# Steps of a batch in cross attention at new places, ranks one batch later, expert weights two batches ahead

### Which function is being tuned?

```
q1, q2 = halves of each head of q;  k1, k2 = halves of each head of k
a1, a2 = softmax(q1 k1 * s), softmax(q2 k2 * s)
attn   = (a1 - lam * a2) @ v * 0.8;  x = layernorm(x + attn @ Wo + b)
scores = x @ gate_w.T                 # 8 experts, two best, with weights
out[t] = sum over its 2 experts of  w * (silu(x W1) * (x W3)) W2
```

### What does the change do?

Three things change in `cross`; nothing in the arithmetic does.

1. The places of the steps: out1 from 5 to 7, heads from 9 to 11, proj from 11 to 13, row0 from 14 to 15, out0 from 17 to 18, turn from 19 to 22; the places of their readers follow, row1's reader moves from 3 to 4, the aggregation from 13 to 15 and the norm's last operation from 18 to 20.
2. The ranks of a group come at place 5 of the following batch instead of place 21, and VectorE reads them at places 5 and 6 of that batch. The wait for that read stands before out1 instead of before score.
3. GpSimd prepares the expert weights of batch c + 2 instead of c.

```diff
-STEP_AT = {"score": (0, -2), "row1": (3, 0), "out1": (5, -1), "heads": (9, -1), "proj": (11, -1),
-           "row0": (14, 1), "out0": (17, 0), "turn": (19, -1)}
-READ_AT = {"score": (1, -2), "row1": (3, 0), "out1": (6, -1), "heads": (10, -1), "proj": (12, -1),
-           "row0": (15, 1), "out0": (18, 0), "turn": (20, -1)}
-RANK_AT = 21
+STEP_AT = {"score": (0, -2), "row1": (3, 0), "out1": (7, -1), "heads": (11, -1), "proj": (13, -1),
+           "row0": (15, 1), "out0": (18, 0), "turn": (22, -1)}
+READ_AT = {"score": (1, -2), "row1": (4, 0), "out1": (8, -1), "heads": (12, -1), "proj": (14, -1),
+           "row0": (16, 1), "out0": (19, 0), "turn": (23, -1)}
+AGGREGATE_AT, NORMALISE_AT = 15, 20
+RANK_AT = 5
-AGGREGATE_AT, NORMALISE_AT = 13, 18
...
-                    if on(c):
-                        split_weights(c)
+                    if on(c + 2):
+                        split_weights(c + 2)
...
-                    elif at == 22:
+                    elif at == PARTS + 5:
                         wait(dve, rank_full, n + 1)
...
-                    elif at == 23:
+                    elif at == PARTS + 6:
                         after(23)
...
                     elif name in ("out0", "out1"):
                         h = int(name[-1])
+                        n = ended_group(c - 2)
+                        if name == "out1" and n is not None:
+                            wait(pe, rank_read, n + 1)
...
-                        for n, (lo, hi) in enumerate(ROUTE_GROUPS):
-                            if hi + 1 <= c - 1:
-                                seen = n + 1
-                                wait(pe, rank_read, seen)
...
-                    wait(pe, read["turn"], min(hi + 1, B))
-                    wait(pe, read["score"], hi)
+                    wait(pe, read["row1"], min(hi + 3, B))
+                    wait(pe, read["score"], min(hi + 1, B))
...
-                        n = ended_group(c - 1)
+                        n = ended_group(c - 2)
                         if e == RANK_AT and n is not None:
                             rank(n)
```

More of the change, by code:

```diff
@@ L680 @@
 CROSS_SCALE = 1.0 / (DH // 2) ** 0.5
-STEP_AT = {"score": (0, -2), "row1": (3, 0), "out1": (5, -1), "heads": (9, -1), "proj": (11, -1),
-           "row0": (14, 1), "out0": (17, 0), "turn": (19, -1)}
-READ_AT = {"score": (1, -2), "row1": (3, 0), "out1": (6, -1), "heads": (10, -1), "proj": (12, -1),
-           "row0": (15, 1), "out0": (18, 0), "turn": (20, -1)}
-RANK_AT = 21
+STEP_AT = {"score": (0, -2), "row1": (3, 0), "out1": (7, -1), "heads": (11, -1), "proj": (13, -1),
+           "row0": (15, 1), "out0": (18, 0), "turn": (22, -1)}
+READ_AT = {"score": (1, -2), "row1": (4, 0), "out1": (8, -1), "heads": (12, -1), "proj": (14, -1),
+           "row0": (16, 1), "out0": (19, 0), "turn": (23, -1)}
+EVACUATE_AT = ((14, 0), (2, -1))
+AGGREGATE_AT, NORMALISE_AT = 15, 20
+RANK_AT = 5
 ROUTE_GROUPS = ((0, 8), (8, 16), (16, 24), (24, 28), (28, 30), (30, 32))
@@ L688 @@
 ROUTE_OPS = 26
-EVACUATE_AT = ((14, 0), (2, -1))
-AGGREGATE_AT, NORMALISE_AT = 13, 18
 def ended_group(c):
@@ L1133, in route @@
                             tt(pos[:, i, 0:size], place[:, 0:size], onehot[:, i, 0:size], ALU.mult).then_inc(route_ops, 1)
-                    elif at == PARTS + 1:
+                    elif at == PARTS + 7:
                         after(25)
                         reduce(slot[:, :, 0:size], pos[:, :, 0:size], AX.X, ALU.add).then_inc(route_ops, 1)
-                    elif at == PARTS + 2:
+                    elif at == PARTS + 8:
                         after(26)
```

### What did one profiled run look like?

One profiled execution on the slowest core, in us unless ns is written; L12 is line 12 of the kernel. 1 busy time (PEld: TensorE's weight loads), 2 busy tenths in 40 slices (PEclk: granted clock), 3 DMA queues, 4 the chain that ended last, 5 costly groups with the idle time before them and its releaser, 6 DMA issues. The chain is left out here.

```text
span 1893.9 us, 46582 instructions
## 1 busy us (share of the span) xinstructions
PE 1637.0 (86%) x17724; PEld 1241.4 (66%) x17724; DVE 1172.8 (62%) x2648; ACT 914.4 (48%) x2168; POOL 754.2 (40%) x928
## 2 busy tenths in 40 slices
PE   3899999993799999988999998649999999999950
PEld 2566666662466666666666665438888888888840
DVE  4566666653688788888788888434444444444424
ACT  1344444442366666666566566424444444444423
POOL 5333344423255555775587567711111111111106
PEclk9999999996699898999899899869999999999985
DMA  6666666632444444544455444446666666556637
GB/s 168 181 181 177 182 177 187 181 94 66 101 123 131 121 130 104 172 141 122 133 151 145 133 122 145 148 161 234 234 235 234 234 232 226 224 225 223 225 102 188
DMA packets 204149, 317.11 MB, mean 167 GB/s; under 512 B 60600, under 2 KB 170840, under 8 KB 203928
## 3 DMA queue, kind: packets, MB, share of 16 engines
q1 hardware_dynamic: 188280, 247.16, 43.5%
q0 software_dynamic: 15648, 66.97, 9.7%
HBM read 225.84 MB, written 87.89 MB: 166 GB/s over the span
## 5 line engine op out<-in xcount | busy, mean ns | idle before, releaser
L1150 DVE TENSOR_REDUCE cross_mx<-cross_bank_max 112x2 f32<-112x750 f32 x512 | 466.7, 933 | 132.0 <-PE cross_bank_max L1232 127.2
L980 ACT ACTIVATE cross_probs<-cross_bank_score 125x448 f32<-125x448 f32 x768 | 410.2, 543 | 259.0 <-PE cross_bank_score L1222 257.8
L1540 PE MATMUL experts_bank_h<-experts_x_hi,w 128*128 128x256 f16 x2240 | 371.8, 273 | 1.4 <-DVE experts_x_lo L1461 1.4
L1540 PE MATMUL experts_bank_h<-experts_x_lo,w 128*128 128x256 f16 x1120 | 305.9, 273 | 0.0
L1222 PE MATMUL cross_bank_score<-cross_qst,cross_kst 97*125 97x448 f16 x768 | 295.1, 386 | 1.6 <-issue 0.8
L1498 DVE TENSOR_TENSOR experts_hid<-experts_bank_h,experts_gated 128x256 f32<-128x256 f32 x280 | 118.6, 424 | 283.9 <-ACT experts_gated L1437 283.8
L1232 PE MATMUL cross_bank_max<-cross_kst,cross_qst 96*112 96x375 f16 x1024 | 266.1, 343 | 32.6 <-DMA cross_val<-cross_v 30.2
L1411 POOL DMA_INDIRECT y<-experts_y,experts_dest_i x70 | 67.3, 962 | 508.3 <-ACT experts_y L1449 497.7
L1540 PEld LDWEIGHTS experts_bank_h<-experts_x_hi,w 128*128 128x128 f16 x2240 | 219.5, 98 | 27.2 <-DVE experts_x_lo L1461 1.8
L1246 PE MATMUL cross_bank_out<-cross_probs,cross_val 125*32 125x112 f32 x6144 | 209.8, 272 | 0.1
L1437 ACT ACTIVATE experts_gated<-experts_bank_h 128x256 f32<-128x256 f32 x280 | 107.5, 384 | 188.4 <-PE experts_bank_h L1540 184.0
(11 more groups left out here) (216 smaller groups left out, 2772.9 us busy)
## 6 DMA issues: line engine op xcount, KB each, us to landing
w<-w_halves SPq DMA_DIRECT2D x35, 3072.0 KB, 11.9
cross_ew<-in_experts POOLq DMA_DIRECT2D x32, 768.0 KB
w_halves<-cross_ew_half POOLq DMA_DIRECT2D x32, 768.0 KB
cross_kst<-cross_k SPq DMA_DIRECT2D x96, 187.5 KB
cross_v<-front_v SPq DMA_DIRECT2D x24, 531.2 KB
cross_val<-cross_v SPq DMA_DIRECT2D x32, 398.4 KB
front_src<-in_ctx_t SPq DMA_DIRECT2D x24, 500.0 KB, 8.5
experts_rows<-routed SPq DMA_DIRECT2D x35, 260.0 KB, 6.1
```

Of the source, the lines that this page charges most:

```text
L980: nc.scalar.activation(probs[:, e % PROBS], bank_score[e % 2][0:SC, 0:4 * T], ACT.Exp, scale=CROSS_SCALE).then_inc(probs_ready, 1)
L1150: nc.vector.tensor_reduce(mx[:, b % nb, 2 * n:2 * n + 2], bank_max[n % 2][0:T, :, 0:S], AX.X, ALU.max).then_inc(max_read, 1)
L1540: last = nc.tensor.matmul(bank_h[f % 4][:, mat * BLOCK:(mat + 1) * BLOCK], w13(p, wh, mat, k, f), xt[:, p, k], start=n == 0, stop=n == len ...
```

### What were the times without the change?

| | |
|---|---|
| median of three runs | 1888.92 us |
| the profiled execution | 1895.68 us |
| its span (first to last instruction) | 1893.9 us |
| PE busy | 1637.0 us (86%) |
| PE weight load busy | 1241.4 us (66%) |
| DVE busy | 1172.8 us (62%) |
| ACT busy | 914.4 us (48%) |
| POOL busy | 754.2 us (40%) |
| mean granted TensorE clock | 0.933 |

### What happened to the run time?

Run time went down by 1.1%.

The kernel after takes **1872.55 us** (median of 4, 1870.12 to 1875.2) where before takes 1891.95 (median of 4): ratio 0.989, interval 0.985 to 0.994. That is 19.4 us or 1.1% less, clear of no change.

The account below looks back on a forecast made before the run. TensorE sets the pace in cross, held back by the turn's wait and the low clock. Terms -41.0 + 31.2 + 6.9 + 2 + 3 - 16.5 - 8.1 = -22.5 us, from 1888.9, give 1866 us (range 1832 to 1887).

Parts of the forecast that it names:

- The turn's wait: At turn, TensorE's wait for VectorE's product of out0 goes entirely: -41.0 us over 30 batches.
- Row0's wait: At row0, a new wait for projection's reader, 1.04 us in each of 30 batches: +31.2 us.
- Rival (b): Row0 does not wait, VectorE's order at place 14 being misread or VectorE running ahead: 1835 us, chance 0.12.
- Score: At score, one place after turn is read, a longer wait: +6.9 us for 30 batches at 0.23.
- Heads: At heads, the distance to out1's reader stays the same, in places of the same pattern: nothing.
- SyncE's row: The row of half 0 (L839) has less time until the next batch's first scores: +2 us.
- Rival (d): SyncE's row lands late and holds the first scores in every batch: up to 1926 us, chance 0.10.
- GpSimd on heads: GpSimd's L915 lengthens L1030 at out1, where heads waits: +3 us, between 0 and 24.
- Rival (c): GpSimd falls on heads in half of the batches or more: 1876 us, chance 0.10.
- The clock: Low clock gone in the first eight batches, half gone in routing-group stretches and at the end: -16.5 us.
- Rival (a): Short stalls at heads, row0 and score still lower the clock, 16.5 us not gained: 1883 us, chance 0.18.
- Weights: At the end of cross, the last batch's statistics no longer wait behind GpSimd's split: -8.1 us.

Follow-up runs that it names:

- Experiment 5: Kernel before with GpSimd's subtraction L915 made a copy of one operand (output wrong): 1870.75 us, ratio 0.989.
- experiment 3: Kernel after with VectorE reading proj before the reduction of place 14 instead of behind it: 1857.89 us, ratio 0.982.
- experiment 1: Kernel before with only the expert weights prepared two batches ahead: 1888.33 us, ratio 0.997.
- experiment 2: Kernel after with all steps back at their old places, ranks (at 4) in the following batch and weights two ahead kept: 1882.78 us, ratio 0.994.
- Experiment 12: Kernel of experiment 2 with the turn alone moved, to 21 (its read 22): 1840.82 us, ratio 0.972.
- experiment 11: Kernel before with the turn alone one place later, at 20 (its read 21): 1862.43 us, ratio 0.984.
- experiment 4: Kernel of experiment 3 with out1 also normalised before the reduction of place 8: 1865.25 us, ratio 0.985.
- experiment 8: Kernel after with heads, projection and row0 one place later (12, 14, 16), their reads and the aggregation too: 1867.05 us, ratio 0.987.
- experiment 9: Kernel after with the edits of experiment 3 and experiment 8 together: 1862.2 us, ratio 0.982.
- experiment 6: Kernel after with row0 alone one place later, at 16 (its read 17): 1868.31 us, ratio 0.988.
- experiment 10: Kernel of experiment 9 with GpSimd's subtraction L915 made a copy of one operand (output wrong): 1848.68 us, ratio 0.977.

### Why was the prediction right, and where it was not?

The time was forecast at 1866 us; 1872.55 lies in its range and in the forecast case's own range. By the forecast's own line of 1870 us it counts as the same and not as faster, to which it had given 0.40 and 0.50.

- **The turn's wait** (-41.0): right. No line of it is left. The forecast saw that the stall is 1.78 us in the eleven batches where L915 holds L1030 and 0.96 in the undisturbed ones, but counted this as part of the wait and did not ask what a collision costs through the clock. Experiment 5 shows that the collision makes the difference: with L1030 at 0.41 us the stall is 1.20.
- **Row0's wait** (+31.2): right in mechanism and size, 1.01 us of path a batch for 1.04; the list counts 25.5, 0.85 a batch, since it has only the time in which TensorE is idle. Rival (b) is out.
- **Score** (+6.9): right; 0.25 us up to the step in the undisturbed batch (1.33 less 1.08) where 0.23 was forecast, 0.31 up to the scores behind it (976.73 less 975.02 is 1.71, and 991.95 less 990.55 is 1.40).
- **Heads** (nothing): the step that failed. Its own wait stayed (10.3 to 9.4 us; it would have been a nothing), but behind it stand maxima now, and these meet a VectorE busy with heads' operations: 0.34 us a batch. I compared the step's distance to its reader, not what follows the step. With 0.13 for projection and out1, which take longer right behind weigh (0.95 against 0.86 us and 0.48 against 0.44 to the next scores), the undisturbed batch was forecast at 20.6 to 21.1 us and took 21.50. The terms of one undisturbed batch are -1.03 + 1.01 + 0.34 + 0.31 + 0.13 = +0.76, measured +0.78.
- **SyncE's row** (+2): it lands after 1.6, 3.0 and 5.5 us (least, middle, most); one wait of 0.5. Rival (d) did not happen.
- **GpSimd on heads** (+3): L1030 of out1 takes 0.31 us in seven of the first eight batches, L1040 of out0 0.69, the latter hidden. Heads' wait did not grow. Rival (c) is out. L915 costs L1030 0.81 us (experiment 5's rows of before), L925 0.55 (experiment 3). So the Trainium skill's rule ("SBUF — State Buffer", "Who interferes with whom"), that a VectorE instruction with two SBUF inputs is blocked by any GpSimd instruction that reads SBUF, agrees with the subtraction, the addition and the cast. It is too wide for the multiplication L909: beside it L1030 took 0.18 us when it began 1.07 us behind L909's start. But the forecast took from this one row that L909 never holds L1030, and that is too much: in its first 0.64 us it does, as the last section shows.
- **The clock** (-16.5): right in sign, half of the size. 71.7 us at the low level went to none, which is 27 us at the forecast's 0.37 and 32 at the 0.45 that neighbouring batches show. The batches of routing groups kept the clock too; I had given them half. Rival (a), that short stalls are enough, is out: stalls of 0.85 us in each batch and 25.5 in sum leave the clock at 1.00 in the kernel after. In other arrangements single falls did come behind short stalls (last section).
- **Weights** (-8.1): the gap is gone, by 8.05 us. From the loop's last reduction to the end of the last scatter it is only 5.4 us less (1196.4 to 1243.8 before, 1175.4 to 1217.4 after), since the steps' later places bring the last statistics 2.7 us later after it.
- **The ranks** (0): experiments 1 and 2 differ by 5.5 us with intervals that overlap; nothing shown.

The sum came out near because errors cancel: 14 us more at heads, projection and out1 (0.47 x 30), 16 less for the clock (32 for 16.5), 5 less for the row and GpSimd, 3 more at the end. From -22.5 that makes -26 or so, and the spans differ by 25.7. In other words, and with the clock's price of 0.45 an estimate: the clock gave 32 us and the end 5, and all else in the moved steps together cost some 12, where the forecast had 16.5, 8 and a cost of 2. That the time came out within 7 us of the forecast is in part luck: the mis-sized clock hid the cost at heads.

The forecast saw that the change swapped one reader's wait for another; it did not ask what the turn would be worth without the swap. Experiment 12 keeps the turn's move, with one place less, and drops the other moved steps, and it is 32 us faster. Row0 one place closer to projection's reader, and heads in front of maxima, cost about what the turn's move gave in the batches that had no collision. Out1, out0 and the readers that moved with them were not tried one by one.

### To carry to other kernels

When several steps move together, price each one as if it moved alone: here the turn's was worth 32 to 42 us (experiments 11 and 12), and the version with the others moved too is 32 us slower than experiment 12. If a stall has two lengths in one trace, find what the long one has beside it before pricing it; here it was an operation of another engine, and the long stall cost a second time through the clock. Taking away a wait on the engine that paces the loop helps only if the engine it waited for has caught up by the next place: count what follows the step as well as what precedes it.

### What did the runs show of the hardware?

- **The clock fell behind the long stalls of TensorE.** Of before, two windows of one view, either side of a fall, which came 1.1 us behind a stall of 1.77 that ended at 602.02:

```profile
599.70:603.10 3.40, 1.63 (x31) 1.21 (x23) 2.61 (x6) 1.27 (x4) 3.25 (x4) 1.00 0.14 45
603.10:606.50 3.40, 3.40 (x32) 2.03 (x31) 1.66 (x2) 1.87 (x5) 3.12 (x3) 0.50 0.00 0
```

| kernel | turn's stall where L1030 is held, us | wait of turn in the loop, us | loop at 1.2 GHz, us | mean granted clock, all executions |
|---|---|---|---|---|
| before | 1.78 | 41.0 | 71.7 | 0.930 to 0.942 |
| weights alone (1) | 1.77 | 41.9 | 95.6 | 0.930 to 0.945 |
| new ranks, old places (2) | 1.77 | 41.9 | 75.1 | 0.935 to 0.946 |
| subtraction made a copy (5) | 1.20 | 35.3 | 30.7 | 0.937 to 0.946 |
| turn at 20 (11) | 1.11 | 22.6 | 10.2 | 0.945 to 0.948 |
| turn at 21 (12) | 0.60 | 7.9 | 0 | 0.949 to 0.954 |
| after | none (row0 0.85) | 0 | 0 | 0.951 to 0.952 |

  The three middle columns are of the profiled execution; the last covers the whole kernel. The wait's sum falls by 14% from before to experiment 5 and the low time by 57%; in ordinary batches it is gone. In before, ten of the 14 stalls of 1.77 us or more had a fall within 2 us, and none of the fifteen of 0.96. The other four long ones had none, and the eleventh fall came behind a stall of 1.01 at heads. Experiment 11 has 15 stalls of turn of 1.1 to 1.3 us and one fall. In experiments 3, 4 and 8 seven falls stand at stalls of 1.38 to 2.50 us. Falls behind short stalls exist: at the five falls of experiment 9 the longest stalls were 1.46, 2.43, 0.70, 1.20 and 1.38 us, and one fall each of experiments 3 (at 879.6 us), 6 and 10 has nothing longer than 0.51, 0.51 and 0.70 in the ten us ahead. These three and the one of 0.70 in experiment 9 all stand where the first of the two batches of a routing group ends. So the length of a single stall alone doesn't say when the clock falls, and why these fell stays open.
- **What holds VectorE's small operations.** L1030 takes 0.18 us alone, 0.99 where GpSimd's subtraction L915 starts 0.19 before it, 0.73 where the addition L925 does so by 0.05, 0.41 where a copy of one operand stands in L915's place. In each of these it ends 0.02 to 0.05 us behind GpSimd's instruction: one operand or two, it is held to the end. The multiplication L909 is different, as these rows of experiment 12 show, VectorE, then GpSimd:

```profile
775.36 0.49 DVE L1030 TENSOR_TENSOR cross_weight<-cross_recip,cross_coef 112x16 f32<-112x16 f32 x1
```

```profile
775.21 1.49 POOL L909 TENSOR_SCALAR cross_ew_big<-cross_ew 128x512 f32<-128x512 f32 x1
```

  L1030 ends 0.64 us behind the start of L909, which runs on for 0.85. In the 14 traces every L1030 that began in the first 0.4 us of an L909 ended 0.63 to 0.65 us behind that start, and every one that began after 0.5 us took 0.17 or 0.18. VectorE's operations with an operand from PSUM were never held: L1035 took 0.42 or 0.43 us and L1028 0.24 to 0.26 in all 896 cases each, most of them beside a running GpSimd instruction. Whether the DMA's issue L918 or the addition L925 made L1040 1.28 us wasn't tried apart; L1040 began 0.38 us before L925 did, so L925 alone can't be it. Of the 22 L1030 that began during the DMA's issue L912, 17 ended 0.72 to 0.74 us behind its start, L912 itself taking 0.65; during the scatter's issue L900 none of 192 was held.
